# A four-stage transformer kernel: VectorE's order, the down-projection's banks and the place of turned x in the feed-forward

### Which function is being tuned?

```python
def fp4_quant_dequant(x):                      # blocks of 16
    xb = x.reshape(shape[:-1] + (shape[-1] // BLOCK, BLOCK))
    scale = jnp.maximum(jnp.max(jnp.abs(xb), axis=-1, keepdims=True) / 6.0, 1e-12)
    xn = xb / scale
    return (_GRID[jnp.searchsorted(_MID, jnp.abs(xn))] * jnp.sign(xn) * scale).reshape(shape)
def fp4_linear(x, w):
    return jnp.einsum('bsk,nk->bsn', fp4_quant_dequant(x), fp4_quant_dequant(w))
def _L1_ffn_ref(x, w_gate, w_up, w_down):      # 128 -> 352 -> 128
    h = jax.nn.silu(fp4_linear(x, w_gate)) * fp4_linear(x, w_up)
    return fp4_linear(h, w_down)
x = _layernorm(x + _L1_ffn_ref(x, w_gate, w_up, w_down))
```

### Which lines change?

VectorE's order within a round becomes: two products, x's maximum, two products, h's maximum, statistics, h's rescale, h's scale and inverses, x's remaining six steps, h's last three. The statistics first add the down-projection and x into an SBUF tile `res`, and bn_stats and the normalization read it there; the identity matmul is left out. The down-projection gets two PSUM banks in turn, and the turned x moves into the first bank of the turned h. GpSimd computes the inverse deviation ahead of x's rounding, and ScalarE normalizes ahead of copying turned h.

```diff
--- before.py
+++ after.py
@@ -1693,6 +1693,7 @@
         h_hat = sb("h_hat", [P, QT, FI])
         h_hatT = sb("h_hatT", [P, 3, QT * P])
         limits = sb("limits", [P, 2, HB_])
+        res = sb("res_f", [P, QT, D])
         y = sb("y_f", [P, 2, QT, D])
         stats = sb("stats_f", [P, QT, 6])
         spare = sb("spare_f", [P, 1])
@@ -1702,8 +1703,7 @@
         ps_g = ps("ps_g", [P, 2, 512])
         ps_u = ps("ps_u", [P, 2, 512])
         ps_t = ps("ps_tf", [P, 2, QT * P])
-        ps_x = ps("ps_x", [P, QT * P])
-        ps_d = ps("ps_d", [P, QT * D])
+        ps_d = ps("ps_d", [P, 2, QT * D])
 
         names = ("f_weights_in", "f_ident_ok", "f_consts", "w_zeroed", "w_chain", "w_turned", "wT_ok",
                  "x_chain", "f_pool_x", "x_hat_ok", "x_turned", "xT_ok", "gate_ps", "up_ps", "silu_ok", "h_ok",
@@ -1791,10 +1791,10 @@
                 x_round(1)
 
                 def body(r, par):
+                    if exists(r - 2):
+                        inverse_deviation(r - 2)
                     if exists(r + 2):
                         x_round(r + 2)
-                    if exists(r - 2):
-                        inverse_deviation(r - 2)
                     if exists(r):
                         h_round(r, par)
                 rounds(pool, body)
@@ -1828,14 +1828,14 @@
                     act.wait_ge(x_turned, r + 1)
                     if not isinstance(r, int) or r > 1:
                         act.wait_ge(up_ps, (r - 1) * QT)
-                    nc.scalar.copy(x_hatT[:, par], ps_x[:]).then_inc(xT_ok, 1)
+                    nc.scalar.copy(x_hatT[:, par], ps_t[:, 0]).then_inc(xT_ok, 1)
 
                 def normalize(r, par):
                     act.wait_ge(rstd_ok, r + 1)
                     if not isinstance(r, int) or r > 1:
                         act.wait_ge(y_out[par], 8 * (r - par))
                     for t in range(QT):
-                        nc.scalar.activation(y[:, par, t], ps_d[:, t * D:(t + 1) * D], ACT.Identity, scale=rstd[:, 1, t:t + 1],
+                        nc.scalar.activation(y[:, par, t], res[:, t], ACT.Identity, scale=rstd[:, 1, t:t + 1],
                                              bias=rstd[:, 3, t:t + 1]).then_inc(y_ok, 1)
 
                 x_turned_out(0, 0)
@@ -1845,12 +1845,12 @@
                 def body(r, par):
                     if exists(r):
                         gates(r, (2, 3))
+                    if exists(r - 2):
+                        normalize(r - 2, par)
                     if exists(r - 1):
                         h_turned_out(r - 1)
                     if exists(r + 1):
                         gates(r + 1, (0, 1))
-                    if exists(r - 2):
-                        normalize(r - 2, par)
                     if exists(r + 2):
                         x_turned_out(r + 2, par)
                 rounds(act, body)
@@ -1898,10 +1898,14 @@
 
                 def statistics(r):
                     dve.wait_ge(down_ps, r + 1)
+                    after(dve, y_ok, r * QT)
+                    nc.vector.tensor_tensor(res[:], ps_d[:, r % 2].rearrange("p (t d) -> p t d", d=D),
+                                            x_all[:, r * QT:(r + 1) * QT, :], ALU.add).then_inc(f_chain, 1)
+                    dve.wait_ge(f_chain, 2 * r + 1)
                     for t in range(QT):
-                        last = nc.vector.bn_stats(stats[:, t], ps_d[:, t * D:(t + 1) * D])
+                        last = nc.vector.bn_stats(stats[:, t], res[:, t])
                     last.then_inc(f_chain, 1)
-                    dve.wait_ge(f_chain, r + 1)
+                    dve.wait_ge(f_chain, 2 * r + 2)
                     after(dve, rstd_ok, r)
                     nc.vector.memset(spare[:], 0.0)
                     for t in range(QT):
@@ -1911,17 +1915,24 @@
                 def body(r, par):
 
                     if exists(r):
-                        for t in range(QT):
-                            product(r, t)
-                            if exists(r + 2):
-                                x_measure(r + 2, (range(0, 2), range(2, 5), range(5, 7), ())[t])
+                        product(r, 0)
+                        product(r, 1)
+                    if exists(r + 2):
+                        x_measure(r + 2, range(0, 1))
+                    if exists(r):
+                        product(r, 2)
+                        product(r, 3)
                         h_measure(r, par, range(0, 1))
+                    if exists(r - 2):
+                        statistics(r - 2)
                     if exists(r - 1):
                         h_scale(r - 1, 1 - par)
-                    if exists(r - 2):
-                        statistics(r - 2)
                     if exists(r):
-                        h_measure(r, par, range(1, 7))
+                        h_measure(r, par, range(1, 4))
+                    if exists(r + 2):
+                        x_measure(r + 2, range(1, 7))
+                    if exists(r):
+                        h_measure(r, par, range(4, 7))
                 rounds(dve, body)
 
             @block.tensor
@@ -1939,10 +1950,10 @@
 
                 def turn_x(r):
                     pe.wait_ge(x_hat_ok, r + 1)
-                    if not starts(r):
-                        pe.wait_ge(xT_ok, r)
+                    after(pe, xT_ok, r)
+                    after(pe, hT_ok, 3 * (r - 3) + 1)
                     for t in range(QT):
-                        last = nc.tensor.transpose(ps_x[:, t * P:(t + 1) * P], x_hat[:, t * D:(t + 1) * D], ident[:])
+                        last = nc.tensor.transpose(ps_t[:, 0, t * P:(t + 1) * P], x_hat[:, t * D:(t + 1) * D], ident[:])
                     last.then_inc(x_turned, 1)
 
                 def up(r, par, tiles):
@@ -1958,6 +1969,7 @@
 
                 def turn_h(r):
                     pe.wait_ge(h_hat_ok, r + 1)
+                    pe.wait_ge(xT_ok, min(r + 3, QROUNDS))
                     for c, (a, n) in enumerate(FC3):
                         bank = (c + c // 2) % 2
                         if c == 2:
@@ -1969,13 +1981,12 @@
                         last.then_inc(h_turned, 1)
 
                 def down(r):
-                    after(pe, y_ok, r * QT)
-                    nc.tensor.matmul(ps_d[:], ident[:], x_all[:, r * QT:(r + 1) * QT, :].rearrange("p t d -> p (t d)"), start=True, stop=False)
                     pe.wait_ge(hT_ok, 3 * (r + 1))
+                    after(pe, f_chain, 2 * (r - 2) + 1)
                     for t in range(QT):
                         for c, (a, n) in enumerate(FC3):
-                            last = nc.tensor.matmul(ps_d[:, t * D:(t + 1) * D], h_hatT[0:n, c, t * P:(t + 1) * P], downT[0:n, c],
-                                                    start=False, stop=(t == QT - 1 and c == 2))
+                            last = nc.tensor.matmul(ps_d[:, r % 2, t * D:(t + 1) * D], h_hatT[0:n, c, t * P:(t + 1) * P], downT[0:n, c],
+                                                    start=(c == 0), stop=(c == 2))
                     last.then_inc(down_ps, 1)
 
                 turn_x(0)
```

### What does the profiler show before the change?

How to read it: one execution, slowest core, us unless ns; L and a number is a source line. 1 busy time by engine, 2 the same in 40 slices (tenths; PEclk the granted TensorE clock), 3 DMA queues, 4 the chain that set the end, 5 groups by cost and what they waited for, 6 DMA issues and landing times. The chain is left out here.

```text
span 2871.5 us, 66122 instructions
## 1 busy us (share of the span) xinstructions
PE 2400.2 (84%) x24701; PEld 1648.7 (57%) x24701; DVE 2021.3 (70%) x4826; ACT 1890.5 (66%) x4825; POOL 1590.4 (55%) x1218
## 2 busy tenths in 40 slices
PE   7999999999999984794178888888888888947776
PEld 4666666666666654794146565566556656625554
DVE  5777777777777752467457677677777776769995
ACT  5888888888888851452178778878887888712222
POOL 3433444344434422645247767777677777847775
PEclk9999999999999985897579999999999999967778
DMA  3000000000000013232100000000000000000000
GB/s 84 15 13 15 15 15 13 15 15 15 13 14 14 15 68 92 91 94 79 55 5 5 5 5 5 5 6 5 5 5 5 5 5 3 1 8 12 11 15 23
DMA packets 151659, 63.91 MB, mean 22 GB/s; under 512 B 76449, under 2 KB 146114, under 8 KB 151362
## 3 DMA queue, kind: packets, MB, share of 16 engines
q1 hardware_dynamic: 147266, 51.55, 7.0%
q0 software_dynamic: 4096, 8.40, 1.0%
HBM read 32.64 MB, written 27.26 MB: 21 GB/s over the span
## 5 line engine op out<-in xcount | busy, mean ns | idle before, releaser
L1166 POOL TENSOR_TENSOR prod<-hs,c_rep 128x1024 f32<-128x1024 f32 x256 | 604.0, 2363 | 286.2 <-DVE hs L1402 286.0
L1402 DVE TENSOR_TENSOR_SCAN hs<-decay,ps_bx 128x1024 f32<-128x1024 f32 x256 | 581.3, 2281 | 182.9 <-ACT decay L1299 105.5
L284 ACT ACTIVATE probs<-neg_s,neg_max 128x256 f32<-128x256 f32 x1024 | 511.8, 502 | 64.7 <-DVE neg_max L366 64.4
L366 DVE CUSTOM_DVE_ANT_0 neg_s<-clipped,ps_rel 128x256 f32<-128x256 f32 x1024 | 368.8, 416 | 173.6 <-DVE clipped L355 144.8
L292 ACT COPY probsT<-ps_T 128x512 f32<-128x512 f32 x512 | 294.4, 575 | 144.4 <-PE ps_T L490 144.4
L1299 ACT ACTIVATE decay<-ps_dec 128x1020 f32<-128x1020 f32 x256 | 260.3, 1017 | 181.6 <-PE ps_dec L1533 181.3
L1290 ACT ACTIVATE w_bx<-uT,b_tok 128x256 f32<-128x256 f32 x896 | 375.8, 497 | 0.1
L355 DVE TENSOR_SCALAR clipped<-ps_qk 128x1024 f32<-128x1024 f32 x256 | 312.0, 1219 | 71.9 <-PE ps_qk L466 66.6
L1533 PE MATMUL ps_dec<-delta,sel_a 64*128 64x256 f32 x2048 | 310.2, 424 | 37.8 <-ACT decay L1299 37.3
L1546 PE MATMUL ps_bx<-ident_s,w_bx 128*128 128x128 f32 x2048 | 286.0, 285 | 26.6 <-ACT w_bx L1290 26.6
L466 PE MATMUL ps_qk<-kT,q_blk 64*128 64x256 f32 x2048 | 293.2, 405 | 3.3 <-POOL q_blk L193 1.8
(11 more groups left out here) (255 smaller groups left out, 4031.5 us busy)
## 6 DMA issues: line engine op xcount, KB each, us to landing
q_c<-q_dram SPq DMA_DIRECT2D x512, 8.0 KB
rows_by_expert<-zero_rows SPq DMA_DIRECT2D x20, 256.0 KB, 4.2
rows<-rows_by_expert SPq DMA_DIRECT2D x20, 256.0 KB, 3.0
outputs_by_expert<-y_st SPq DMA_DIRECT2D x20, 256.0 KB
w_all<-in_moe_packed_w SPq DMA_DIRECT2D x1, 4624.0 KB, 14.9
x_st<-in_attn_x SPq DMA_DIRECT2D x32, 128.0 KB, 2.1
q_dram<-qT SPq DMA_DIRECT2D x32, 128.0 KB, 1.7
x_dram<-x_all SPq DMA_DIRECT2D x8, 512.0 KB, 3.2
```

The lines of the kernel that those rows point to most:

```text
L284: last = nc.scalar.activation(probs[:, u % 2, n], neg_s[:, u % 2, n], ACT.Exp, scale=-1.0, bias=neg_max[:, u % 2, n:n + 1], accum_out=row_ ...
L366: last = nc.vector.tensor_tensor_reduce(out=neg_s[:, u % 2, n], in0=clipped[:, u % 4, hh, c], in1=ps_rel[:, c, hh], scale=-1.0, scalar=3.0 ...
L1166: nc.gpsimd.tensor_tensor(prod[:, n % 4], hs[:, n % 4], c_rep[:, k].unsqueeze(1).to_broadcast([P, CT, L]), ALU.mult).then_inc(prod_ok, 1)
L1402: nc.vector.tensor_tensor_scan(hs[:, n % 4].rearrange("p j t -> p (j t)"), decay[:, n % 4].rearrange("p j t -> p (j t)"), ps_bx[:, n % 2], ...
```

### How fast was the old version?

| | before |
|---|---|
| median of 3 runs | 2875.26 us (2868.05 to 2875.88) |
| profiled execution, its own time | 2873.25 us |
| its span | 2871.5 us |
| mean granted TensorE clock | 0.906 of full speed |
| busy share of the span: PE, DVE, ACT, POOL | 84%, 70%, 66%, 55% |
| 2700 to 2800 us: PE, DVE, ACT, POOL busy | 73.61, 96.41, 29.14, 73.92 us |
| 2700 to 2800 us: granted TensorE clock | 0.77 |

### Did it help?

Run time went up by 0.74%.

| | before | changed |
|---|---|---|
| median | 2872.15 us (2868.05 to 2875.88, 6 runs) | 2894.65 us (2888.59 to 2898.21, 6 runs) |
| ratio | | 1.0074, 95% interval 1.0057 to 1.0091 |
| profiled execution: its own time, its span | 2873.25 us, 2871.5 us | 2898.21 us, 2896.5 us |
| 2700 to 2800 us: PE, DVE, ACT, POOL busy | 73.61, 96.41, 29.14, 73.92 us | 67.36, 83.45, 29.62, 80.02 us |
| 2700 to 2800 us: granted TensorE clock | 0.77 | 0.78 |

What follows compares the result with a forecast made beforehand. The prediction took the loop through late x_hat as the bound: 19.6 us a round against 18.55. Sixteen times 1.05 is 17 us, the tail returns about 1, giving 2891 us; range 2855 to 2920.

Steps and rivals of the forecast that it cites:

- VectorE was the bound before, with two tiny operations held up: Feed-forward rounds of 18.55 us: VectorE busy nearly throughout; two 32-column operations take 1.85 and 2.51 us, ending with GpSimd's pass.
- x_hat comes late and a loop closes: Feed-forward round: x's quantization behind h's rescale delays x_hat for PE's turn; loop of 18.8 to 19.8 us, taken as 19.6.
- both collisions: GpSimd's three passes on x: 3.9 us alone, 5.2 against VectorE's h multiplication, 6.2 if the two magic steps collide too.
- The magic steps collide too: VectorE's two magic steps against GpSimd's passes on x: left open, raising those passes from 5.2 to 6.2 us.
- TensorE's waiting may lower its clock: PE in the feed-forward rounds: waiting may lower its clock, the reason for taking 19.6 us from 18.8 to 19.8.
- The tail returns about 1.: End of the feed-forward: about 1 us comes back against the 17 us that the sixteen rounds add.
- Sixteen times 1.05 us, 17 us: All sixteen feed-forward rounds: each 1.05 us longer, 17 us together.
- The strongest way to the other side: Feed-forward: x_hat in time, VectorE's 15.5 to 17 us sets the round, near 2840 us; faster by over 0.3%: 0.25.

### Why was the prediction right in its direction, and where it missed?

The forecast was 2891 us, slower, and 2894.65 us was measured (before: 2872.15). The main cause is that the change delays two things for which TensorE waits in its fixed order. One was forecast: the held-up operations are out of VectorE's way, but x_hat, the quantized x, comes so late that x's path through TensorE, VectorE and GpSimd closes into a loop of 19.07 us, longer than the 18.55 us that VectorE's own work took before. The other was not: the copies of turned h, which now stand behind the normalization on ScalarE, close a second loop of the same length and lengthen the last rounds. With x measured one round further ahead, so that TensorE's turn of x waits for x_hat no more, the changed kernel took 2881.42 us; with ScalarE's old order (turned h copied out ahead of the normalization) put back as well, 2864.53 us and 17.78 us a round.

- **VectorE was the bound before, with two tiny operations held up.** Right. x's scale and inverse took 1851 and 2511 ns beside GpSimd's long passes, and 185 and 192 ns once moved away from them. The Trainium skill states the rule in "SBUF — State Buffer", section "Who interferes with whom": a VectorE instruction with two SBUF inputs contends with a GpSimd instruction that reads SBUF, and whichever has the shared interface blocks the other. The trace agrees with these numbers; one GpSimd operation that did not hold such operations up is told in the last section.
- **x_hat comes late and a loop closes.** Right. Measured, from one end of x_hat (2699.54 us) to the next (2718.61 us): turn of x (its transposes) to the end of the down-projection 5.76 us (forecast 5.8); statistics with the added sum 1.97 (2.5); rescale 1.59 (1.6); h's inverses 1.10 (1.3); x's steps 2.45 (2.4); GpSimd's passes 6.20 (5.2 or 6.2). In sum 19.07 us. The forecast's parts came to 19.8 us with both collisions, and it took 19.6; the statistics were taken 0.5 us too long and h's inverses 0.2. One reading was off without bearing on the sum: before, x_hat was ready 6.7 to 7.4 us ahead of its turn, not 8.
- **The magic steps collide too.** This was left open, and they do: 1.84 us where they took 0.89, and GpSimd's second pass on x 1.79 where it took 1.26 us. Its first pass, 2.58 us, runs against VectorE's h multiplication, as was forecast. The Trainium skill's "SBUF — State Buffer", in the same section, says that tensor_scalar can run in a two-port mode and then contends with GpSimd as well; the magic steps' 1.84 us agree.
- **TensorE's waiting may lower its clock.** Not behind x_hat's wait in the changed kernel: in the eleven steady rounds after the first TensorE waits 0 to 0.99 us there, and behind a wait of 0.70 us the granted clock is 1.00. With ScalarE's old order put back alone, the wait was 2.03 us, the clock behind it 0.65 and 0.59, and the round 20.51 us in the mean. But in one round of that kernel the clock behind a wait of 2.61 us stayed at 1.00, and the round took 19.10 us: the slower clock costs the time, and the length of the wait alone does not bring it.
- **"The tail returns about 1."** This is the step that failed. The last three rounds and the end cost 12.3 us more than before (74.7 against 62.4 us), more than half of the 22.6 us that the feed-forward lost between the two profiles. The forecast looked at the identity matmul alone. The first of these rounds is a full one of 19.07 us in the changed kernel, as the last x is measured in it, and took 14.71 us before. In the others there is no x; what sets them is the path of h: copies of turned h behind the normalization on ScalarE (TensorE waits 3.56 us), and statistics ahead of the rescale on VectorE. With ScalarE's old order put back alone the last two rounds together fell from 34.17 to 29.23 us; with the statistics alone put back behind the rescale only to 33.21, as the normalization, and the copies behind it, then came later.
- **Sixteen times 1.05 us, 17 us.** Too much: twelve steady rounds cost 8.6 us more, 0.72 us each (0.52 us in most, more in the first). This excess and the missing tail made up for each other in part, so luck has a share in how close the total came: the kernel was forecast 16 us slower, and it is 22.5 us slower. The totals lie closer only because the forecast started from 2875.26 us and the kernel before has a median of 2872.15 us in six runs.
- **The second loop was not forecast.** The turn of h, behind the normalization, takes as long as x's path: in those eleven rounds TensorE finds x_hat ready or waits 0.99 us at most. So either edit alone left the other loop: with x further ahead alone 18.53 us a round, with ScalarE's old order alone 20.51 us.
- **The strongest way to the other side** was that x_hat still comes in time and VectorE's own 15.5 to 17 us set the round. By the forecast's own rows VectorE's work is 14.6 us (18.55 less 3.96 for the two held-up operations), or 15.2 with the added sum. Measured, it was busy for 15.9 us a round in the changed kernel: the collisions that the new order brings (0.95 us on each of h's two magic steps) were left out. And with both loops opened, by x further ahead and ScalarE's old order, the round was 17.78 us, with VectorE busy for 16.2 of them, so waits remain that this number left out too.

What stays open: how much the added sum, the banks and the statistics alone cost, since with x put back in its old place another loop set the round, one through GpSimd's new order (21.54 us a round); and the 1.7 us ahead of the first rescale.

### What carries over to other kernels?

When an operation is moved behind others on a saturated engine, follow its result to the next place where an engine in fixed order waits for it, and sum the path once around to where it starts again; if the sum exceeds the round, the saved busy time comes back as waiting. Working one round further ahead opens such a loop. Look for a second loop of nearly the same length, since freeing one of them can give back little or even cost (here -13.2 us for one and +10.5 us for the other) where freeing both gives 30 us. Cost the last rounds on their own: they have another bound than the steady ones.

### What did the runs show of the hardware?

- VectorE operations with two SBUF inputs were not held up by every GpSimd operation. Beside GpSimd's power of 128x4 elements (1.02 us), which reads SBUF too, VectorE's h inverse and x scale, both with two SBUF inputs, took their usual 0.25 and 0.18 us in the changed kernel; beside GpSimd's passes of 3.16 us x's scale and inverse ended with the pass, after 1.85 and 2.51 us, in the kernel before.
- The reverse is visible as well: GpSimd's addition of 128x4 elements, 0.20 us before the change, took 1.49 us when VectorE's rescale of 1.59 us had just begun.
- With ScalarE's old order put back alone, an idle stretch of 2.03 us on TensorE was followed by 4.5 us at a granted clock of 0.65 and 0.59 with the engine busy throughout; in another round of that kernel 2.61 us idle at the same place were followed by a clock of 1.00, and so were 0.70 us idle in the changed kernel.
